# Two sparse attention layers over 8192 rows: both loops ordered by single tiles, with one more gather buffer, two product buffers and one block for all loads

### What is the reference?

```python
def layer0(features, adj, Wq, Wk):            # KEEP_RATIO 0.5
    Qn = cos_normalize(features @ Wq.T); Kn = cos_normalize(features @ Wk.T)
    att = softmax(where(adj > 0, Kn @ Qn.T, NEG), axis=1)
    prop = att @ features                     # rows without an edge keep their features
    return 0.5 * prop + 0.5 * features

def layer1(node_features, adj, W, b_W, a_vec, b_a):
    h = node_features @ W.T + b_W
    e = leaky_relu((h @ a1)[:, None] + (h @ a2)[None, :] + b_a, 0.2)
    return softmax(where(adj > 0, e, NEG), axis=1) @ h

h = relu(layernorm(x)); x = x + layer0(h, adj, Wq, Wk)
h = relu(layernorm(x)); x = x + layer1(h, adj, W, b_W, a_vec, b_a)
```

### What does the change do?

The first block is gone: its loads, constants and weight products stand at the head of the one remaining block, x ahead of the weights, each consumer with a wait of its own. The early scans of ten tiles are placed at other groups. The loop of layer 0 goes by single tiles t instead of pairs, every stage with a lag of its own in turns; the four pieces of a tile are folded in two halves, before and after the weighted sum. There are five gather buffers instead of four, two product buffers instead of one, three buffers of diagonals instead of two. Offsets have a PSUM bank of their own, and transposes and projections of the second layer share one. In layer 1 the weighted sum of a tile is moved one turn later on TensorE, its copy of weights to the next turn on ScalarE, and its finish behind the scores of the tile two later on VectorE.

```diff
-    GR, ER, HR = 4, 6, 8
+    GR, ER, HR, DR = 5, 6, 8, 3
     LEAD = 5
+    AHEAD = 2 * LEAD
...
-        prod = sb("prod", [P, SLOTS, D])
-        wraw = prod[:, 0:3, :].rearrange("p s c -> p (s c)")
-        diag = [sb(f"diag{p}", [P, K, D]) for p in range(2)]
+        assert pos[0] <= g_at + GR * SLOTS * ROW
+
+        prod = [sb(f"prod{p}", [P, SLOTS, D]) for p in range(2)]
+        qksq = [prod[p][:, 0:2 * TB, :] for p in range(2)]
+        wraw = prod[0][:, 0:3, :].rearrange("p s c -> p (s c)")
+        diag = [sb(f"diag{p}", [P, K, D]) for p in range(DR)]
...
-        with nc.Block() as block:
-            @block.sync
-            def _(sp):
-                for k, m in enumerate((wq, wk, w)):
-                    sp.dma_start(wraw[:, k * D:(k + 1) * D], m).then_inc(s_w, 16)
-                sp.dma_start(avec[:, 0:1], a_vec[D:2 * D].rearrange("(p o) -> p o", o=1)).then_inc(s_w, 16)
...
+        def loads_sync(sp):
+            def load_x(b):
+                sp.dma_start(res[:, 8 * b:8 * b + 8, :], x_t[:, 8 * b:8 * b + 8, :]).then_inc(s_x[b], 16)
+
+            load_x(0)
+            for k, m in enumerate((wq, wk, w)):
+                sp.dma_start(wraw[:, k * D:(k + 1) * D], m).then_inc(s_w, 16)
+            sp.dma_start(avec[:, 0:1], a_vec[D:2 * D].rearrange("(p o) -> p o", o=1)).then_inc(s_w, 16)
+            sp.dma_start(avec[:, 1:2], a_vec[0:D].rearrange("(p o) -> p o", o=1)).then_inc(s_w, 16)
+            sp.dma_start(bcol[:, :], b_w.rearrange("(p o) -> p o", o=1)).then_inc(s_w, 16)
+            sp.dma_start(brow[:, 0:D], b_w.rearrange("(o p) -> o p", o=1)).then_inc(s_w, 16)
+            sp.dma_start(brow[:, D:D + 1], b_a.rearrange("(o p) -> o p", o=1)).then_inc(s_w, 16)
+            for b in range(1, 4):
+                load_x(b)
+            for m in range(RING):
+                load_piece(sp, m)
+            for b in range(4, 8):
+                load_x(b)
+            sp.wait_ge(s_edged, 1)
+            for p, tab in enumerate((tab0, tab1)):
+                sp.dma_start(tab[0:1, :], edge_row[:, p, :]).then_inc(s_edge, 16)
+
+        def constants_gpsimd(pool):
+            link = Chain(pool, s_cpool)
+            link(nc.gpsimd.memset(ident[:, :], 0.0))
...
+        def weights_tensor(pe):
+            pe.wait_ge(s_const, 2)
+            pe.wait_ge(s_w, 128)
...
+        def constants_vector(dve, link):
+            link.add(nc.vector.memset(eps[:, :], EPS))
+            link(nc.vector.memset(eps_kept[:, :], EPS * KEEP ** -2))
+            nc.vector.memset(last16[:, :, :], 0.0).then_inc(s_cdve, 1)
+            nc.vector.memset(rest_bits[:, :], 0).then_inc(s_cdve, 1)
+            for p in range(HR):
+                nc.vector.memset(hst[p][:, :, ONE], 1.0).then_inc(s_cdve, 1)
+            for p in range(2):
+                nc.vector.memset(tw[p][:, :, ONE], 1.0).then_inc(s_cdve, 1)
+
+            link(nc.vector.memset(edge_row[:, :, :], 0.0))
+            nc.vector.memset(edge_row[:, 1, D:D + 1], -FAR).then_inc(s_edged, 1)
+            dve.wait_ge(s_const, 1)
+            for b in range(BITS):
+                nc.vector.tensor_scalar(fold[:, b, :], ident[:, :], float(1 << (POS + b + ONE8)), None,
+                                        ALU.mult).then_inc(s_cdve, 1)
...
+        def weights_vector(dve):
+            dve.wait_ge(s_w, 128)
+            nc.vector.tensor_tensor(asum[:, :], avec[:, 0:1], avec[:, 1:2], ALU.add).then_inc(s_asum, 1)
+            dve.wait_ge(s_wt, 1)
+
+            nc.vector.tensor_scalar(proj[:, 0:2 * D], ps[3][:, 0:2 * D], 1.0 / KEEP, None, ALU.mult).then_inc(s_wcopied, 1)
+            nc.vector.tensor_scalar(proj[:, 2 * D:3 * D], ps[3][:, 2 * D:3 * D], KEEP ** -2, None,
+                                    ALU.mult).then_inc(s_wcopied, 1)
+            dve.wait_ge(s_wt, 2)
+            nc.vector.tensor_copy(wa[:, :], ps[7][:, 0:ROW]).then_inc(s_wcopied, 1)
+            nc.vector.tensor_copy(bias[:, :], ps[7][:, 2 * D:3 * D]).then_inc(s_wcopied, 1)
+            nc.vector.tensor_copy(c0[:, :], ps[7][:, 3 * D:3 * D + 1]).then_inc(s_wcopied, 1)
+
+        COPIED = 5
...
-            edge_scores(0)
-            for t in range(T):
-                p, q = t % 2, t % GR
+            def transposes(t):
+                p = t % 2
...
+
+            edge_scores(0)
+            for t in range(T + 1):
                 if t + 1 < T:
                     edge_scores(t + 1)
+                if t >= 1:
+                    weighted(t - 1)
+                if t < T:
+                    transposes(t)
...
         def lists_scalar(act):
-            for t in range(T):
+            def copy_weights(t):
+                p = t % 2
+                act.wait_ge(s_tr1, t + 1)
+                if t >= 2:
+                    act.wait_ge(s_pv1, t - 1)
+                nc.scalar.copy(WT[p], WT_ps[p][:, 0:EDGES].rearrange("p (s c) -> p s c", s=C)).then_inc(s_WT, 1)
+
+            def own_weights(t):
                 p = t % 2
                 act.wait_ge(s_sc, t + 1)
+                nc.scalar.activation(ex[p], sc[p], ACT.Exp, bias=negm[:, p:p + 1]).then_inc(s_ex1, 1)
+                act.wait_ge(s_ex1, t + 1)
                 if t >= 2:
                     act.wait_ge(s_pv1, t - 1)
-                nc.scalar.activation(ex[p], sc[p], ACT.Exp, bias=negm[:, p:p + 1]).then_inc(s_ex1, 1)
-                act.wait_ge(s_ex1, t + 1)
                 for s in range(K):
                     last = nc.scalar.activation(diag[p][:, s, :], ident[:, :], ACT.Copy, scale=ex[p][:, s:s + 1])
-                    if s == K // 2:
-                        act.wait_ge(s_tr1, t + 1)
-                        nc.scalar.copy(WT[p], WT_ps[p][:, 0:EDGES].rearrange("p (s c) -> p s c", s=C)).then_inc(s_WT, 1)
                 last.then_inc(s_dg1, 1)
+
+            for t in range(T + 1):
+                if t >= 1:
+                    copy_weights(t - 1)
+                if t < T:
+                    own_weights(t)
...
             for t in range(T):
                 p, q = t % 2, t % GR
-                if t >= 1:
-                    finish(t - 1)
                 s1 = s1_all[:, t:t + 1]
                 dve.wait_ge(s_T, t + 1)
                 if t >= 2:
-                    dve.wait_ge(s_ex1, t - 1)
+                    dve.wait_ge(s_tr1, t - 1)
+                    dve.wait_ge(s_dg1, t - 1)
...
                 nc.vector.tensor_scalar(negm[:, p:p + 1], negm[:, p:p + 1], -1.0, None, ALU.mult).then_inc(s_sc, 1)
+                if t >= 2:
+                    finish(t - 2)
                 if t + 1 < T:
                     masks(t + 1)
+            finish(T - 2)
             finish(T - 1)
...
-        early = [1 + 3 * t // 2 for t in range(2 * LEAD)]
-        assert early[-1] < NB
+        early = [1, 2, 4, 5, 6, 8, 9, 10, 12, 13]
+        assert len(early) == AHEAD and early[-1] < NB - 1
+        LAST = T + 12
 
         with nc.Block() as block:
             @block.sync
             def _(sp):
-                for p, tab in enumerate((tab0, tab1)):
-                    sp.dma_start(tab[0:1, :], edge_row[:, p, :]).then_inc(s_edge, 16)
...
+                constants_gpsimd(pool)
                 for b in range(NB):
                     residuals(b)
+                pool.wait_ge(s_res0, NB)
...
-                def folds(t):
-                    if t >= 2:
-                        pe.wait_ge(s_free, t - 1)
-                    nc.tensor.matmul(keys_ps[t % 2], ones16[:, :], word_at[:, :], start=True, stop=False)
-                    for f in range(PIECES):
+                def folds(t, first=0, end=PIECES):
+                    if first == 0:
+                        if t >= 2:
+                            pe.wait_ge(s_free, t - 1)
+                        nc.tensor.matmul(keys_ps[t % 2], ones16[:, :], word_at[:, :], start=True, stop=False)
+                    for f in range(first, end):
...
+                weights_tensor(pe)
                 transposes(0)
                 for b in range(NB):
                     if b + 1 < NB:
                         transposes(b + 1)
                     if b in early:
+                        if b == early[0]:
+                            pe.wait_ge(s_cdve, MADE)
+                            pe.wait_ge(s_const, CONSTANTS)
                         folds(early.index(b))
+                    if b == NB - 1:
+                        offsets(off0_ps, 0, LEAD)
                     project(b)
                 pe.wait_ge(s_sq, 2 * NB)
                 pe.wait_ge(s_kc, NB)
-                offsets(0, LEAD)
-                for i in range(-1, PAIRS + 2):
-                    if 0 <= i + 1 < PAIRS:
-                        owners(2 * i + 2)
-                        owners(2 * i + 3)
-                    if LEAD <= i + LEAD + 1 < PAIRS:
-                        folds(2 * (i + LEAD + 1))
-                    if i == PAIRS:
+                for t in range(-2, LAST):
+                    if t + 2 < T:
+                        owners(t + 2)
+                    scan = t + AHEAD + 1
```

(203 more changed lines are left out.)

131 lines of the change are left out of this document (41 added, 90 removed).

### What did one profiled run look like?

The page is one execution under the profiler, slowest core; times in us unless marked ns, Lnnn a source line. Parts: engine busy times, 40 slices in busy tenths (PEclk is TensorE's granted clock), DMA queues, the critical chain, the costliest instruction groups (busy, mean ns, idle before and its releaser), DMA issues.

```text
span 1775.0 us, 19479 instructions
## 1 busy us (share of the span) xinstructions
PE 1058.2 (60%) x4937; PEld 809.3 (46%) x4937; DVE 1016.5 (57%) x4044; ACT 714.5 (40%) x2594; POOL 1141.6 (64%) x1200
## 2 busy tenths in 40 slices
PE   2976677767676767776644235555555555555555
PEld 1643245444454444454444234444444444444444
DVE  2886577767768668668666334444444444444443
ACT  2552245546546546546467522222222222222222
POOL 0224665665766766656667647777777777777775
PEclk9988687888877888878867666666666666666666
DMA  7999999999999999999622212222222222222222
GB/s 241 391 365 351 388 369 367 359 354 376 366 354 364 354 362 377 357 351 364 242 52 59 53 40 60 59 59 60 58 59 60 59 59 60 59 60 59 59 59 45
DMA packets 109406, 363.63 MB, mean 205 GB/s; under 512 B 24933, under 2 KB 58088, under 8 KB 76520
## 3 DMA queue, kind: packets, MB, share of 16 engines
q1 hardware_dynamic: 55272, 277.05, 39.3%
q0 software_dynamic: 36864, 76.75, 18.8%
q10 hardware_dynamic: 17152, 8.52, 1.8%
HBM read 349.51 MB, written 12.72 MB: 204 GB/s over the span
## 4 chain that ended last, share of the span: by engine, by line
POOL 37%; issue 22%; PE 20%; ACT 9%; DVE 8%; DMA 2%; POOLq 0%; ACTq 0%; DVEq 0%
POOL arena L415 31%; PE ps L849 10%; PE ps L820 6%; ACT prod L933 5%; POOL arena L779 4%; ACT diag L943 2%; PE ps L837 2%; DMA arena<-in_adj_dram 2%; DVE R L1113 1%; DVE R L1112 1%; POOL res L766 1%; DVE prod L1131 1%; POOL arena L765 1%; PE ps L352 1%; ACT arena L927 1%
## 5 line engine op out<-in xcount | busy, mean ns | idle before, releaser
L779 POOL DMA_INDIRECT arena<-tab,idx_all x576 | 555.8, 965 | 296.2 <-issue 165.2
L415 POOL DMA_INDIRECT arena<-tab,idx_all x576 | 547.8, 951 | 198.9 <-issue 175.2
L820 PE MATMUL ps<-arena,fold 128*128 128x512 fp8e4 x1024 | 267.0, 414 | 19.7 <-DMA arena<-in_adj_dram 19.7
L849 PE MATMUL ps<-arena,diag 128*128 128x130 f32 x768 | 164.8, 393 | 188.7 <-issue 143.3
L462 ACT ACTIVATE arena<-arena,negm 128x390 f32<-128x390 f32 x64 | 39.7, 620 | 547.6 <-DVE negm L518 547.6
L849 PEld LDWEIGHTS ps<-arena,diag 128*128 128x128 f32 x768 | 149.2, 294 | 209.1 <-issue 192.5
L451 PE MATMUL ps<-arena,diag 128*128 128x130 f32 x768 | 189.9, 437 | 90.8 <-ACT diag L465 90.8
L933 ACT ACTIVATE prod<-prod,arena 128x128 f32<-128x128 f32 x576 | 222.5, 389 | 37.1 <-DVE prod L1133 37.1
L451 PEld LDWEIGHTS ps<-arena,diag 128*128 128x128 f32 x768 | 170.7, 332 | 115.1 <-ACT diag L465 115.1
L442 PE MATMUL ps<-ident,arena 128*128 128x128 f32 x192 | 54.3, 416 | 254.4 <-ACT arena L462 254.4
L488 DVE TENSOR_SCALAR share<-ps,none_all 128x1 f32<-128x1 f32 x64 | 14.0, 218 | 332.7 <-PE ps L451 332.7
(11 more groups left out here) (167 smaller groups left out, 1936.9 us busy)
## 6 DMA issues: line engine op xcount, KB each, us to landing
arena<-in_adj_dram SPq DMA_DIRECT2D x256, 1024.0 KB, 11.3
arena<-tab,idx_all POOLq DMA_INDIRECT x1152, 2.6
tab<-arena ACTq DMA_DIRECT2D x16, 260.0 KB, 14.4
tab<-tw ACTq DMA_DIRECT2D x32, 130.0 KB, 12.3
res<-in_x_dram SPq DMA_DIRECT2D x8, 512.0 KB, 7.5
out_dram<-arena SPq DMA_DIRECT2D x64, 64.0 KB, 1.6
prod<-in_L_gnn_Wq_dram SPq DMA_DIRECT2D x1, 64.0 KB
prod<-in_L_gnn_Wk_dram SPq DMA_DIRECT2D x1, 64.0 KB
```

The source lines that it names most:

```text
L415: pool.indirect_dma_start(out=G[q][:, s, :], out_offset=None, in_=tab1, in_offset=bass.IndirectOffsetOnAxis(ap=idx_all[:, t, s:s + 1], axi ...
L779: pool.indirect_dma_start(out=G[q][:, s, :], out_offset=None, in_=tab0, in_offset=bass.IndirectOffsetOnAxis(ap=idx_all[:, t, s:s + 1], axi ...
L820: last = nc.tensor.matmul(keys_ps[t % 2], fold[:, PIECE_BITS * f + b, :], ring8[m % RING][:, b * WORDS:(b + 1) * WORDS], start=False, stop ...
L849: last = nc.tensor.matmul(pv_ps[p][:, 0:ROW], lhs, G[q][:, s, :], start=s == 0, stop=s == SLOTS - 1)
```

### How long did it take before?

| quantity | value |
|---|---|
| time, median of 3 runs (lowest to highest) | 1775.82 us (1775.24 to 1775.91) |
| the profiled execution | 1776.8 us, its span 1775.0 us |
| TensorE busy (matmul), weight load | 1058.2 us (60%), 809.3 us (46%) |
| VectorE busy | 1016.5 us (57%) |
| ScalarE busy | 714.5 us (40%) |
| GpSimd busy | 1141.6 us (64%) |
| read from and written to HBM | 349.51 MB, 12.72 MB |

### What did the forecast say?

Bounds in turn: nearly full DMA engines to about 880 us, GpSimd's issue of the remaining gathers, then layer 1's back-to-back gathers on GpSimd. Gains 12 + 18 + 9 + 2 = 41 us gave about 1735 us, range 1708 to 1764 us.

### What happened to the run time?

The kernel now needs 4.5% less time.

The changed kernel takes 1695.1 us (median of 8 runs, 1693.62 to 1697.81) where the kernel before took 1775.38 us in runs beside it: a ratio of 0.9553, 95% interval 0.9542 to 0.9563. It is faster by 80 us, about twice what was forecast, and outside the range.

A forecast was written before the change was run, and what follows sets the result against it.

The forecast's parts named there:

- layer 1 would hardly move: Layer 1: no change, its gathers being 723 us of back-to-back work on GpSimd that the change leaves alone.
- the loop: Loop of layer 0: no longer freeing four pieces at once by pairs gains 18 us of a possible 33 us.
- The front: Start of the kernel: without the first block the folds start earlier, closing the DMA gap at 35-45 us; 12 us less.
- The tail: Gathers behind the adjacency: fifth buffer and single tiles remove GpSimd's 10.3 us of waits for weighted sums; 9 us less.
- the drain: Passage into layer 1, 23.7 us: keeps its chain of hand-overs and gets 2 us shorter.
- The rival: Loop of layer 0: engines block each other every tile, 0.9 us more over 54 tiles, 1804 us; chance of slower 0.06.

### Why was the prediction too small?

The direction was right, and so was the claim that layer 1 would hardly move (its gathers took 3.6 of 722 us less); the size was half of what came (41 us forecast, 80 measured), because the loop of layer 0 was taken to be nearly bound by its transfers.

**The main cause.** In the old loop a turn of two tiles was a ring of hand-overs between TensorE and VectorE. VectorE read, ahead of its masks, the offsets that TensorE made behind its weighted sums and folds; and TensorE's next weighted sums waited for weights that VectorE made behind masks, products and extractions. Each stood while the other worked: in 580 us of the loop VectorE waited 148.2 us for the offsets and TensorE 87.9 us ahead of weighted sums, but only 3.1 us for adjacency. A pair took 27 us, 13.54 us a tile. Moving that one read behind the masks and the first products, with a PSUM bank for the offsets, in the otherwise old kernel took it from 1775.7 to 1722.5 us and its loop to 12.50 us a tile; the whole change reaches 12.42. So cutting the ring is worth 53 us, and the changed loop's 55 us lie where that cut alone leads: at the rate of the transfers. That these bind the new loop was shown by reading a quarter less adjacency in it: 11.66 us a tile, 1660 us. The missing first block is worth another 16 to 17 us (below); the last 10 of the 80 us were not taken apart by runs.

**The step that failed: the loop, forecast 18 us, measured 55 (52 by the end of the folds).** The DMA share of 0.97 in the loop was read as 97% of what the engines can give, the most to be had as 665 x (1 - 0.97/1.02) = 33 us; the gaps were laid to turns by pairs, which free four pieces of adjacency at once; and a little over half of the room was taken. Three things were wrong.

- *The gaps did not come from the pairs.* The old kernel with only the read of the offsets moved still goes by pairs, and its loop reaches a share of 1.01 and 394 GB/s, against 0.97 and 364 before and 1.02 and 395 with the whole change.
- *The room was larger than the share said.* The share rose by 5%, the bytes by 8.5%; by bytes the room was 665 x (1 - 364/395) = 52 us, though the 395 is known only from the new loop. By queue, in the same 580 us of the loop (packets, MB, share of 16 engines), before:

```profile
q1 hardware_dynamic: 25031, 182.26, 78.3%
q0 software_dynamic: 12361, 25.73, 17.3%
```

  and after:

```profile
q1 hardware_dynamic: 27092, 197.28, 85.2%
q0 software_dynamic: 13613, 28.31, 14.5%
```

  The adjacency (q1) costs the same engine time a byte in these two loops: 182.26 MB in 0.783 x 580 = 454 us is 401 GB/s, and 399 GB/s after. The gathers (q0) do not: 25.73 MB in 100 us is 256 GB/s before, 28.31 MB in 84 us is 337 GB/s after. More gathered bytes took less busy time afterwards, so 0.97 was not 97% of a fixed capacity. What stretches a gather's packets was not tried. The Trainium skill ("Perfetto Trace Analysis", Identifying the Most-Contended Engine) advises HBM utilization, which goes by bytes moved, instead of occupancy for DMA, since 16 engines make occupancy misleading; the trace agrees in this, with 5% against 8.5%.
- *Half of the room was taken without a reason.* The waits told that the transfers did not bind: in 580 us TensorE waited 3.1 us for adjacency, against 148.2 us of VectorE for the offsets, and the chain of work that ended last had no transfer in it from 205 us to the end of the folds. A loop that never waits for its stream can gain until it does; after the change it waits 158.1 us.

**The front, forecast 12 us, measured 18 by the end of the folds of tile 14.** The forecast counted the idle 10 us of the DMA engines at 35 to 45 us, and its mechanism was right. With the first block put back into the changed kernel this gap came back, the kernel took 17 us more, and the fold of tile 14 was 16.2 us later: so the block is 16 to 17 of the 18 us, and only the size was low. By the first matmul of tile 14 the front gained 21.7 us; the 4 us between the two come from folds that the changed order spreads over more time.

**The tail, forecast 9 us and 2 us in the drain, measured 7 in all, by the end of the last fold.** The forecast counted 10.3 us of GpSimd's waits for weighted sums from 870 us on. Half of these, 5.1 us, end at 871.2 us, ahead of the last fold, and belong to the loop. Behind it such waits fell from 5.1 to 0.6 us. There were also fewer gathers left to issue (GpSimd's gathers alone from there, count in brackets), before:

```profile
879.50:1016.00 136.50, 99.86 (x102) 0.71 0.27 57
```

  and after:

```profile
809.30:936.00 126.70, 96.01 (x98) 0.70 0.28 59
```

  Four gathers at 0.98 us and 0.3 us between them are 5.1 us. Against this the drain did not get 2 us shorter: the wait for the last rows of the second table grew from 23.7 to 26.6 us. It is 26.3 to 26.6 us in all four runs of the new order and 23.3 to 23.9 us in all three of the old one, so it comes with the order.

**The rival, single tiles that hold each other up at every turn and take 0.9 us a tile more (a price for which no row was named), did not come,** but it was near: with four instead of five gather buffers the same order takes 13.87 us a tile, 0.3 more than the old loop, and 1781 us, no better than the kernel before. The fifth buffer alone gains nothing in the old order (1777.5 against 1775.7 us). It is a condition of the new order, not a cause of the gain. Of the second product buffer no run was made; in the old loop products waited for scores 1.0 us in all.

### What carries over to other kernels?

Before a busy share is taken as a bound, look who waits: an engine or queue that nothing waits for does not bind, however full it looks. The room above it is read in bytes per microsecond rather than in the share, and even so it is only an upper bound: the old kernel moved 420 GB/s at its best, in a stretch without gathers, and the new loop, which waits for its transfers, 395. Then follow one turn of the chain until it comes back to its start, and look for the link that is only there by the order of the program: here one read that stood ahead of work that did not need it yet, worth 53 of 80 us. Where the view says "issue", look in the timeline for what ended just before: here it was the other half of the ring. A stage that is moved to a later turn holds its buffers for longer, so count the buffers with the lags: with one too few the whole gain was lost.

### What did the runs show of the hardware?

The time that a gather's packets occupy the DMA engines is no fixed cost: the same 520-byte rows moved at 256 GB/s of engine time in the old loop, 337 GB/s in the new one, and 216 GB/s in layer 1, where they are almost alone (30.61 MB, 23.6% of 16 engines from 1000 to 1600 us of the kernel before). The adjacency's 1 MB pieces stayed at 399 to 401 GB/s in these two loops, but that is not fixed either: in the changed kernel with four gather buffers they came to 387 GB/s (178.89 MB, 79.7% of 16 engines in 580 us) and the gathers to 310 (24.99 MB, 13.9%).
